# Attention outputs in two halves, and the second half's 16-way mix scattered during the output projection

## What was changed

The attention outputs lie in two buffers, one for each half; zin of half 1 lies over the buffer of half 0, so its scatters wait for the 16 O products of half 0 alone. SP issues them tile by tile while O of half 1 runs, each in turn with a spill of half 0. The staging of x2 has 16 buffers in half 0 and 12 in half 1, instead of 2 and 2, and one semaphore for each half. The mixing matmuls of half 1 stand two places later, at places 8 to 23; PE waits for xm of half 1 column by column at i = 6. DVE normalizes half 1 after i = 5 and 6 instead of 4 and 5, and SP spills it ahead of the scatters of i = 5 and 6 instead of behind those of i = 4 and 5.

```diff
--- before.py
+++ after.py
@@ -176,7 +176,7 @@
 DONE_AT[0] = -1
 
 
-MIX16_AT = [{6 + u: u for u in range(16)}, {6 + u: u for u in range(16)}]
+MIX16_AT = [{6 + u: u for u in range(16)}, {8 + u: u for u in range(16)}]
 
 
 def up_sequence():
@@ -230,7 +230,7 @@
 
     wkv = at("wkv", 0, 16 * 1024, BF16)
     wo_t = [at(f"wo{m}", 4 * KB * m, 2048, BF16) for m in range(16)]
-    att = at("att", 64 * KB, 16 * T, BF16)
+    att = [at(f"att{h}", (64 + 16 * h) * KB, 16 * 512, BF16) for h in range(2)]
     kbuf = at("kbuf", 96 * KB, 4 * T, BF16)
     vbuf = at("vbuf", 104 * KB, 64 * 64, BF16)
     e_t = [at(f"e{k}", (120 + 2 * k if k < 4 else 182 + 2 * (k - 4)) * KB, 1024, BF16) for k in range(NE)]
@@ -246,8 +246,8 @@
     sq1_t = [at(f"sq1_{k}", (196 + k) * KB, 512, BF16) for k in range(2)]
     mean1 = [at("mean1_0", 198 * KB, 512, F32), at("mean1_1", 80 * KB, 512, F32)]
     rstd1 = [at("rstd1_0", 200 * KB, 512, F32), at("rstd1_1", 82 * KB, 512, F32)]
-    x2s = [[at(f"x2s0_{k}", (202 + k) * KB, 512, BF16) for k in range(2)],
-           [at(f"x2s1_{k}", (84 + k) * KB, 512, BF16) for k in range(2)]]
+    x2s = [[at(f"x2s0_{m}", (4 * m + 2) * KB, 512, BF16) for m in range(16)],
+           [at(f"x2s1_{m}", (84 + m) * KB, 512, BF16) for m in range(12)]]
     zst = [[at(f"zst0_{m}", (160 + m) * KB, 512, BF16) for m in range(16)],
            [at(f"zst1_{m}", 4 * KB * m, 512, BF16) for m in range(16)]]
     zin = [at("zin0", 176 * KB, 16 * 512, BF16), at("zin1", 64 * KB, 16 * 512, BF16)]
@@ -309,7 +309,7 @@
     z1_out = [sem("z1_out0"), sem("z1_out1")]
     cz_out, cz_in = sem("cz_out"), sem("cz_in")
     ring_in = [sem(f"ring{k}") for k in range(SLOTS)]
-    x2_out = [[sem(f"x2_out{h}_{k}") for k in range(2)] for h in range(2)]
+    x2_out = [sem("x2_out0"), sem("x2_out1")]
     y_out = sem("y_out")
     x2_in = [sem("x2_in0"), sem("x2_in1")]
     zs_out = [sem("zs_out0"), sem("zs_out1")]
@@ -342,7 +342,7 @@
     e3 = [e.rearrange("p (a n) -> p a n", a=2) for e in e_t]
     wq3 = [w.rearrange("p (k j) -> p k j", k=16) for w in wq_t]
     wo3 = [w.rearrange("p (k j) -> p k j", k=16) for w in wo_t]
-    at3 = att.rearrange("p (t n) -> p t n", t=16)
+    at3 = [a.rearrange("p (t n) -> p t n", t=16) for a in att]
     r3 = [r.rearrange("p (m n) -> p m n", m=16) for r in r_t]
     zin3 = [z.rearrange("p (u n) -> p u n", u=16) for z in zin]
     xm3 = [x.rearrange("p (u n) -> p u n", u=16) for x in xm]
@@ -385,7 +385,7 @@
             if kind == "q":
                 w, x = wq3[m % WQ][:, k, :], xb[:, k, 512 * h:512 * h + 512]
             else:
-                w, x = wo3[m][:, k, :], at3[:, k, 512 * h:512 * h + 512]
+                w, x = wo3[m][:, k, :], at3[h][:, k, :]
             i = t.matmul(pF[j % 2], w, x, start=(k == 0), stop=(k == 15))
             if k == 15:
                 i.then_inc(pe_f, 1)
@@ -521,8 +521,6 @@
         for i, (m, half) in enumerate(UP_SEQ):
             if i == 0:
                 t.wait_ge(ve_xm, 16)
-            if (m, half) == (4, 1):
-                t.wait_ge(ve_xm, 32)
             at_u = tile_of[(m, half)]
             t.wait_ge(*landed9(at_u))
             if i >= 2:
@@ -530,6 +528,8 @@
             else:
                 t.wait_ge(ve_f, NQ_JOBS + 31 + i)
             for k in range(16):
+                if (m, half) == (4, 1):
+                    t.wait_ge(ve_xm, 16 + k + 1)
                 mm = t.matmul(pU[i % 2], w93[at_u % SLOTS][:, k, :], xm3[half][:, k, :], start=(k == 0), stop=(k == 15))
                 if k == 15:
                     mm.then_inc(pe_up, 1)
@@ -699,9 +699,6 @@
                 s.wait_ge(ve_h, i - 1)
             elif i == 0:
                 s.wait_ge(ve_x2, 16)
-            else:
-                s.wait_ge(x2_out[0][0], 128)
-                s.wait_ge(x2_out[0][1], 128)
             s.activation(out=silu_t[i % 2][:, :], in_=pG[i % 2], func=AF.Silu,
                          scale=wsg64[:, m:m + 1]).then_inc(sc_silu, 1)
 
@@ -773,7 +770,7 @@
             p, h = GROUPS[gi]
             v.wait_ge(sc_rec, gi + 1)
             v.wait_ge(ve_dr, gi + 1)
-            v.tensor_tensor(out=at3[:, p, 512 * h:512 * h + 512], in0=xa_t[gi % 2][:, :],
+            v.tensor_tensor(out=at3[h][:, p, :], in0=xa_t[gi % 2][:, :],
                             in1=rec_t[gi % 2][:, :], op=ALU.mult).then_inc(ve_att, 1)
 
         take(0)
@@ -815,9 +812,9 @@
         def normal(h, m):
             n = 16 * h + m
             v.wait_ge(gp_sub, n + 1)
-            if m >= 2:
-                v.wait_ge(x2_out[h][m % 2], 16 * (m // 2))
-            v.tensor_tensor(out=x2s[h][m % 2][:, :], in0=r3[h][:, m, :], in1=rstd1[h][:, :],
+            if m >= len(x2s[h]):
+                v.wait_ge(x2_out[h], 16 * len(x2s[h]))
+            v.tensor_tensor(out=x2s[h][m % len(x2s[h])][:, :], in0=r3[h][:, m, :], in1=rstd1[h][:, :],
                             op=ALU.mult).then_inc(ve_x2, 1)
 
         def mixed(h, place):
@@ -854,8 +851,8 @@
                 v.wait_ge(pe_z, i - 1)
             v.scalar_tensor_tensor(out=h_t[i % 2][:, :], in0=pU[i % 2], scalar=cu_eff[:, m:m + 1],
                                    in1=silu_t[i % 2][:, :], op0=ALU.mult, op1=ALU.mult).then_inc(ve_h, 1)
-            if i in (4, 5):
-                for q in range(8 * i - 32, 8 * i - 24):
+            if i in (5, 6):
+                for q in range(8 * i - 40, 8 * i - 32):
                     normal(1, q)
 
         def take64(half, j):
@@ -983,19 +980,19 @@
 
         def spill(h, m):
             y.wait_ge(ve_x2, 16 * h + m + 1)
-            y.dma_start(out=dx2[m][:, 512 * h:512 * h + 512], in_=x2s[h][m % 2][:, :]).then_inc(x2_out[h][m % 2], 16)
+            y.dma_start(out=dx2[m][:, 512 * h:512 * h + 512],
+                        in_=x2s[h][m % len(x2s[h])][:, :]).then_inc(x2_out[h], 16)
 
         def scatter16(h, m):
             y.wait_ge(sc_z1, 16 * h + m + 1)
             if h == 1 and m == 0:
-                y.wait_ge(pe_f, NQ_JOBS + 32)
+                y.wait_ge(pe_f, NQ_JOBS + 16)
             y.dma_start(out=zin3[h][8 * m:8 * m + 8, :, :], in_=zst[h][m][:, :]).then_inc(z1_out[h], 16)
 
         def scatter64(i):
             m, half = UP_SEQ[i]
             if i == UP_AT[(4, 1)]:
-                for k in range(2):
-                    y.wait_ge(x2_out[1][k], 128)
+                y.wait_ge(x2_out[1], 256)
             y.wait_ge(sc_z, i + 1)
             for b in range(2):
                 y.dma_start(out=z3[half][2 * m + b:2 * m + b + 1, :, :],
@@ -1012,23 +1009,23 @@
                     allow_slow_non_contiguous=True).then_inc(cz_in, 16)
         for m in range(16):
             scatter16(0, m)
-        for m in range(16):
-            spill(0, m)
-        for m in range(16):
-            scatter16(1, m)
+        for m in range(20):
+            if m >= 2 and m < 18:
+                scatter16(1, m - 2)
+            if m >= 4:
+                spill(0, m - 4)
         y.wait_ge(z1_out[1], 256)
+        y.wait_ge(x2_out[0], 256)
         for i in range(128):
+            if i in (6, 7):
+                for m in range(8 * i - 48, 8 * i - 40):
+                    spill(1, m)
             if i >= 1:
                 scatter64(i - 1)
-            if i in (5, 6):
-                for m in range(8 * i - 40, 8 * i - 32):
-                    spill(1, m)
         scatter64(127)
         for d, (m, half) in enumerate(DN_SEQ):
             if d == 0:
                 y.wait_ge(ve_h, 128)
-                for k in range(2):
-                    y.wait_ge(x2_out[0][k], 128)
             if d >= 2:
                 y.wait_ge(ve_r2, d - 1)
             y.dma_start(out=x2_t[d % 2][:, :], in_=dx2[m][:, half * 512:half * 512 + 512]).then_inc(x2_in[d % 2], 16)
```

## The program it belongs to

```python
def fwht(x): ...                       # normalized Walsh-Hadamard over the last dimension
x = layernorm(x + attention(x) @ Wo.T)               # x2 below; 2048 features
f = fwht(x * SU_ug) / 64                             # 2048-point
up, gate = f @ W_up.T * (Ws[:8192] * 64), f @ W_gate.T * (Ws[8192:] * 64)
f = fwht(silu(gate) * up * SU_dp) / 64               # 8192-point
x = layernorm(x + f @ W_down.T * (Ws_dp * 64))
```

## Baseline

| | |
|---|---|
| time, median of 3 runs | 2113.36 us (2023.06 to 2213.62) |
| the profiled execution's own time | 2022.19 us |
| its span, slowest core | 2020.6 us (cores 2009.6 to 2020.6) |
| PE busy | 1837.7 us (91%) |
| DVE, ACT, POOL busy | 391.4, 478.2, 179.1 us |
| mean granted clock of TensorE, slowest core | 0.973 |
| DMA moved | 178.02 MB, of it 46.17 MB by the hardware queue that SP feeds |

### Its profile

The page is one execution under the profiler, slowest core; times in us unless marked ns, Lnnn a source line. Parts: engine busy times, 40 slices in busy tenths (PEclk is TensorE's granted clock), DMA queues, the critical chain, the costliest instruction groups (busy, mean ns, idle before and its releaser), DMA issues.

```text
span 2020.6 us, 24416 instructions; the slowest of 8 cores (2009.6 to 2020.6 us)
## 1 busy us (share of the span) xinstructions
PE 1837.7 (91%) x8847; PEld 809.3 (40%) x9026; DVE 391.4 (19%) x635; ACT 478.2 (24%) x723; POOL 179.1 (9%) x292
## 2 busy tenths in 40 slices
PE   5998888999176999999999999999998999999994
PEld 2333333344033444444444444444433444444441
DVE  0133333135061111111111111111135000000008
ACT  0266666554011111111111111111134000000001
POOL 3000000013310000000000000000000000000000
PEclk9999999999588999999999999999999999999997
DMA  9525531515666787878888888878890554455434
GB/s 146 77 48 92 88 58 47 141 24 105 102 86 105 91 96 89 98 90 97 92 91 94 90 94 89 95 91 98 90 96 6 92 89 74 75 91 94 75 58 167
DMA packets 85266, 178.02 MB, mean 88 GB/s; under 512 B 12288, under 2 KB 45184, under 8 KB 85152
## 3 DMA queue, kind: packets, MB, share of 16 engines
q0 software_dynamic: 40064, 130.29, 49.0%
q1 hardware_dynamic: 45088, 46.17, 13.5%
HBM read 273.01 MB, written 12.59 MB: 141 GB/s over the span
## 4 chain that ended last, share of the span: by engine, by line
PE 81%; issue 5%; DMA 4%; DVE 4%; ACT 3%; SPq 2%; POOL 1%; DVEq 0%; ACTq 0%; POOLq 0%
PE ps L533 21%; PE ps L549 21%; PE ps L611 20%; PE ps L389 8%; PE ps L402 2%; DVE zmix L863 2%; DMA wkv<-wkv 2%; ACT e L642 2%; PE ps L418 2%; DMA x2scratch<-x2s 1%; PE ps L519 1%; DMA zin<-zst 1%; SPq L992 1%; PE ps L421 1%; PE ps L565 1%
## 5 line engine op out<-in xcount | busy, mean ns | idle before, releaser
L533 PE MATMUL ps<-xm,wslot 128*128 128x512 bf16 x2008 | 462.8, 380 | 15.9 <-DVE xm L835 13.7
L549 PE MATMUL ps<-xm,wslot 128*128 128x512 bf16 x2006 | 465.1, 382 | 2.2
L611 PE MATMUL ps<-zmix,wslot 128*128 128x512 bf16 x2007 | 454.3, 379 | 3.1 <-DVE zmix L863 0.9
L533 PEld LDWEIGHTS ps<-xm,wslot 128*128 128x128 bf16 x2048 | 200.9, 98 | 257.5 <-issue 17.5
L549 PEld LDWEIGHTS ps<-xm,wslot 128*128 128x128 bf16 x2048 | 201.6, 98 | 244.8 <-issue 6.0
L611 PEld LDWEIGHTS ps<-zmix,wslot 128*128 128x128 bf16 x2048 | 200.1, 98 | 243.1 <-issue 1.8
L855 DVE SCALAR_TENSOR_TENSOR hact<-ps,fmisc,silu 128x512 bf16<-128x512 f32 x128 | 96.1, 751 | 775.4 <-ACT silu L705 775.4
L705 ACT ACTIVATE silu<-ps,fmisc 128x512 f32<-128x512 f32 x128 | 88.0, 687 | 409.0 <-PE ps L549 400.4
L692 ACT CAST zt<-ps 128x512 bf16<-128x512 f32 x128 | 75.0, 586 | 411.7 <-PE ps L519 402.8
L642 ACT ACTIVATE e<-ps 128x1024 bf16<-128x1024 f32 x192 | 148.3, 808 | 86.0 <-PE ps L402 85.7
L389 PE MATMUL ps<-xbuf,wq 128*128 128x512 bf16 x482 | 120.0, 380 | 5.9 <-issue 3.5
(11 more groups left out here) (81 smaller groups left out, 872.5 us busy)
## 6 DMA issues: line engine op xcount, KB each, us to landing
wslot<-wu POOLq DMA_DIRECT2D x68, 512.0 KB, 10.9
wslot<-wg POOLq DMA_DIRECT2D x68, 512.0 KB, 8.3
wslot<-wd POOLq DMA_DIRECT2D x64, 512.0 KB, 5.5
zmix<-zt SPq DMA_DIRECT2D x256, 64.0 KB, 8.7
wq<-wq POOLq DMA_DIRECT2D x16, 512.0 KB, 5.1
wo<-wo POOLq DMA_DIRECT2D x16, 512.0 KB, 8.0
r<-x SPq DMA_DIRECT2D x8, 1024.0 KB, 9.5
y<-yt SPq DMA_DIRECT2D x32, 256.0 KB, 2.5
```

The source lines that it names most:

```text
L533: mm = t.matmul(pU[i % 2], w93[at_u % SLOTS][:, k, :], xm3[half][:, k, :], start=(k == 0), stop=(k == 15))
L549: mm = t.matmul(pG[i % 2], w93[at_g % SLOTS][:, k, :], xm3[half][:, k, :], start=(k == 0), stop=(k == 15))
L611: mm = t.matmul(pU[d % 2], w93[at_d % SLOTS][:, v % 16, :], z3[half][:, v, :], start=(v == 0), stop=(v == 63))
```

## Forecast, written ahead of the run

The prediction took PE to set the pace except for its standstills between O and up and gate. Of 79 us to win, 18 would stay (12 and 6), so 61 us off 2022 gives 1961 us, range 1942 to 2008.

## On the chip

New time over old: 0.9744, so faster.

The kernel takes 1970.97 us (median of 4 runs, 1968.82 to 1973.44). The ratio to the kernel before is 0.9744, with a 95% interval of 0.9721 to 0.9768: faster by 2.6%, or 52 us of 2022.

A forecast was written before the change was run, and what follows sets the result against it.

The forecast's parts named there:

- What there was to win: Passage from O into up and gate: 73.0 us of PE waits plus an estimated 6 us at lower clock, 79 us.
- 73.0 us of waits: PE standing still: 38.5 us for half 1's scatters, 20.8 us in two waits for hact, 13.7 us for last xm.
- an estimated 6 us of matmuls at the lower clock: Matmuls behind those waits run at a lower clock: 2.6 us lost in one window, an estimated 6 us over all.
- What would be left at the scatters, 12 us: At place 8, last scatters still arrive late, SP's queue being nearly full beside spills and weight loads: 12 us not won.
- What would be left at the staging of half 1, 6 us: Half 1: last four buffers and the eight spills ahead of each scatter at i = 5 and 6 cost 6 us.
- the rival: Spills and scatters saturate the queue, hact waits return, under 40 us won, 1995 us; chance of within 2%: 0.15.

## Review

### Why the prediction came out as it did

The main cause of the measured outcome: before, the 16 scatters of half 1 started only when O and the 16 spills of half 0 were over, and PE stood still 38.5 us for them. The change sends them during O, where the DMA engines have room. The change with its early scatters but the old two staging buffers took 1980.8 us (ratio 0.9802), 40 of the 52 us, and its wait for the scatters was 0.6 us. The buffers alone took 25 us off the kernel before, and 12 on top of the early scatters.

**What there was to win: right.** The prediction counted 73.0 us of waits and an estimated 6 us of matmuls at the lower clock, 79 us. No wait of PE for another engine or a transfer outside this passage moved by more than 2.3 us between the two slowest cores. The clock is real. In the kernel before, behind the three longest waits, 49 matmuls took 11.93 us, 34 took 9.74 and 36 took 9.86; at the 0.215 us of a matmul at full clock that is about 6 us lost, as estimated. After the change, too, PE comes out of each standstill at a granted clock below 1.00 (0.73 from 525 to 535 us, 0.90 from 590 to 600), and 16 matmuls took 5.35 us where 16 otherwise take 3.62:

```profile
525.02 3.62 PE L533 MATMUL ps<-xm,wslot 128*128 128x512 bf16 x8
528.43 0.63 PE L488 MATMUL ps<-zin,cst 128*128 128x512 bf16 x1
...
588.05 0.58 PE L519 MATMUL ps<-hact,cst 128*128 128x512 bf16 x1 [12.46 <-DVE hact L852]
588.43 5.35 PE L549 MATMUL ps<-xm,wslot 128*128 128x512 bf16 x16
593.61 3.62 PE L533 MATMUL ps<-xm,wslot 128*128 128x512 bf16 x16
```

After the wait that ended at 524.6 us, 8 matmuls of 512 columns start at 525.02 us and the one behind them at 528.43, so they started 3.41 / 8 = 0.426 us apart, twice the 0.215 us: the lower of the two clocks, 1.2 GHz. The Trainium skill, "TensorE: Matmul & The Clock Gate", section "Wait — 56ns, not 53.3ns?", gives 426.7 ns for back-to-back matmuls of that size at 1.2 GHz; by that page, the trace agrees.

**What would be left at the scatters, 12 us: right in size by luck, wrong in cause.** 9.8 us of waiting and 2.5 us of slow matmuls (35 in 10.00 us, at 0.215 us each 7.5) make 12.3 on the slowest core; on the other seven the wait was 0.7 to 6.5 us. The prediction's reason was that spills and scatters beside the loads nearly fill SP's queue. They don't: in O the DMA share was 0.73, SP's issues took 0.3 to 0.7 us each, and with two staging buffers the wait was 0.6 us. The 21.36 us that the last scatter, issued at the end of O, takes come from weight loads, which the faster normalizations release together. With the loads from the seventh on held back until the scatters had landed, the wait was 0.6 us too. So the two halves of the change collide, which the prediction, adding them up, did not see: 40 and 25 us alone, 52 together.

**What would be left at the staging of half 1, 6 us: this step failed.** It measured 12.5 us of waiting for hact and 1.8 us of slow matmuls (64 in 15.54 us, at 0.215 us each 13.7), 14.3 in all against the 6, and that is what separates the forecast of 61 us from the 52 measured: 79 - 12.3 - 14.3 = 52.4. The 6 us had no duration behind them: the prediction counted the spills and buffers, and not how long a spill takes to land beside weight loads. Beside five weight loads of 512 KB, issued between 561.9 and 576.1 us, they land in up to 15.2 us. Sixteen buffers in place of 12 changed nothing (1974 us), as SP then waited for the same transfers; holding those loads back until the spills had landed brought the wait to 0.8 us and the time to 1955 us.

**The time: 1961 us is 10 us low, inside the range of 1942 to 2008.** It was worked out from the profiled execution's 2022 us. Set against the median of 2113.36 us it would be a gain of 152 us, about three times what was measured. The sum of 61 us holds from the 2022 us alone, as a change of 3.0%, of which 2.6% came. The chance of 0.82 for faster by over 2% went the way of the result; the rival was a queue saturated by spills and scatters, with the last one landing some 30 us after O and the kernel at 1995 us. The landing came near it, for another reason: the last O product ended at 498.2 us and the last scatter landed at 524.4, 26 us later. But PE had up and gate products to run for most of that time and stood 9.3 us, so the 1995 us did not come about.

### What to carry to other kernels

When a change lets one engine run ahead, look at which transfers its semaphores release, and at what small transfer will then be in flight: here a faster DVE sent weight loads earlier, and they delayed the 128 KB that PE wanted next. More staging buffers mend a wait only until something else waits for the same transfers: from two to 16 and 12 won 25 us, from 12 to 16 in half 1 nothing. Then find out why the transfers land late. One wait on the bulk loads, placed where the small ones must get through, was worth about 5 us (hardly clear of the noise) at one place and 16 us at another in a kernel of 1971, as the held loads were hardly missed in the meantime. Both waits in one kernel were not tried.

### What the runs showed of the hardware

With no weight load issued beside the 16 spills of half 1, a spill of 128 KB landed in 1.7 us at the median and 4.1 at most on the slowest core (medians of 1.7 to 4.4 us, at most 5.5, over the eight). Beside five loads of 512 KB it took 5.9 us at the median and 15.2 at most, and up to 22.1 us with 16 buffers, where all the spills are issued sooner. The loads come from POOL's queue and the spills from SP's. The Trainium skill, "DMA: Bandwidth & Descriptors", section "Issuing engines are not separate DMA queues", says that transfers started by different engines end up on the same 16 DMA engines and interleave there; by that, separate queues give no precedence, and these landings agree.

The order in which transfers are issued mattered more than their sum. With the loads held until those spills had landed the kernel moved the same bytes, with a DMA share of 1.35 from 580 to 590 us and 1.40 from 590 to 600, just after their release at 575 us, and PE waited only 1.5 us for them.
